# Scattered rows that carry two flags in place of their gate

### Which function is being tuned?

```python
def ffn(x, W1, W2, Wg, bg):                 # x: (2, 2048, 128), f32
    xf = x.reshape(b * n, d)
    logits = xf @ Wg + bg
    one_hot = jax.nn.one_hot(jnp.argmax(logits, axis=-1), e, dtype=x.dtype)
    h = jax.nn.gelu(jnp.einsum('td,edh->eth', xf, W1), approximate=True)
    y = jnp.einsum('eth,ehd->etd', h, W2)
    return jnp.einsum('etd,te->td', y, one_hot).reshape(b, n, d)

gb = (2 * (gb >= 0) - 1) * jnp.maximum(jnp.abs(gb), 0.25)
x = x + ga * attention(layernorm(x) * (1 + ca) + sa)
out = x + gb * ffn(layernorm(x) * (1 + cb) + sb)
```

### What was edited?

A row now holds no gate. It has two flags, of which the one of its batch element is 1, and so 264 numbers in place of 392. In `finish` VectorE makes the gate of a tile's rows from both gates and the flags, in two passes, the second of which waits for the first; the gating waits for the second. GpSimd no longer copies the gates into `row_buf` (two copies), and sets four flag columns at the start.

```diff
-ROW = 3 * C + 8
+ROW = 2 * C + 8
+TOKEN_AT, BATCH_AT = 2 * C, 2 * C + 1
...
+        gate_row = [sb(f"gate_row{n}", [P, C]) for n in range(2)]
...
+                for b in range(B):
+                    chain.link(nc.gpsimd.memset(meta[:, b, :, BATCH_AT + b], 1.0))
...
-            for n in range(2):
-                nc.gpsimd.tensor_copy(row_buf[n][:, :, 2 * C:3 * C].rearrange("p (b s) c -> p b s c", b=B),
-                                      mod_bc[:, :, 3, :].unsqueeze(2).broadcast_to([P, B, 2, C])
-                                      ).then_inc(gate_rows, 1)
...
             def route_scatter(r, t):
-                pool.wait_ge(gate_rows, 2)
...
             def finish(n, par, ring, bank, k):
+                if isinstance(n, int) and n == 0:
+                    dve.wait_ge(gates_ready, 1)
...
-                V.tensor_scalar(slot_token[ring][:], row[:, 3 * C:3 * C + 1], float(NO_TOKEN), None, ALU.add)
+                V.tensor_scalar(gate_row[par][:], mod_bc[:, FIRST, 3, :], row[:, BATCH_AT:BATCH_AT + 1], None, ALU.mult
+                                ).then_inc(gate_steps, 1)
+                V.tensor_scalar(slot_token[ring][:], row[:, TOKEN_AT:TOKEN_AT + 1], float(NO_TOKEN), None, ALU.add)
+                dve.wait_ge(gate_steps, 2 * n + 1)
+                V.scalar_tensor_tensor(out=gate_row[par][:], in0=mod_bc[:, LAST, 3, :],
+                                       scalar=row[:, BATCH_AT + 1:BATCH_AT + 2], in1=gate_row[par][:], op0=ALU.mult,
+                                       op1=ALU.add).then_inc(gate_steps, 1)
                 dve.wait_ge(down_mm, n + 1)
-                V.tensor_tensor(y_gated[par], down_bank[bank][:, 0:C], row[:, 2 * C:3 * C], ALU.mult
+                dve.wait_ge(gate_steps, 2 * n + 2)
+                V.tensor_tensor(y_gated[par], down_bank[bank][:, 0:C], gate_row[par][:], ALU.mult
                                 ).then_inc(gated_ready, 1)
```

More of the change, by code:

```diff
@@ L241, in build @@
             sem(n) for n in ("early_rows", "early_codes", "rows_ready", "codes_ready"))
-        tails_ready, closed, gate_rows = sem("tails_ready"), sem("closed"), sem("gate_rows")
+        tails_ready, closed, gate_steps = sem("tails_ready"), sem("closed"), sem("gate_steps")
         row_in = [sem(f"row_in{n}") for n in range(RING)]
@@ L343, in _ @@
             for n in range(2):
-                chain.link(nc.gpsimd.memset(row_buf[n][:, :, 3 * C:ROW], 0.0))
+                chain.link(nc.gpsimd.memset(row_buf[n][:, :, TOKEN_AT:ROW], 0.0))
                 meta = row_buf[n][:].rearrange("p (b s) r -> p b s r", b=B)
-                chain.link(nc.gpsimd.iota(meta[:, :, :, 3 * C], pattern=[[T, B], [P, 2]],
+                for b in range(B):
+                    chain.link(nc.gpsimd.memset(meta[:, b, :, BATCH_AT + b], 1.0))
+                chain.link(nc.gpsimd.iota(meta[:, :, :, TOKEN_AT], pattern=[[T, B], [P, 2]],
                                           base=-NO_TOKEN - n * 2 * P, channel_multiplier=1,
@@ L437, in rows_out @@
                 ready = n + 1 if isinstance(n, int) else pool.to_reg(n + 1)
-                pool.wait_ge(gate_rows, 2)
+                pool.wait_ge(gates_ready, 1)
                 pool.wait_ge(yrow_ready, ready)
@@ L774, in core_rows @@
                 if g:
-                    V.tensor_scalar(row_buf[g % 2][:, :, 3 * C], row_buf[g % 2][:, :, 3 * C], 4.0 * P, None, ALU.add)
+                    V.tensor_scalar(row_buf[g % 2][:, :, TOKEN_AT], row_buf[g % 2][:, :, TOKEN_AT], 4.0 * P, None, ALU.add)
             def core_x1(g):
```

### What does the profiler show before the change?

How to read it: one execution, slowest core, us unless ns; L and a number is a source line. 1 busy time by engine, 2 the same in 40 slices (tenths; PEclk the granted TensorE clock), 3 DMA queues, 4 the chain that set the end, 5 groups by cost and what they waited for, 6 DMA issues and landing times.

```text
span 264.3 us, 10876 instructions
## 1 busy us (share of the span) xinstructions
PE 221.0 (84%) x4167; PEld 173.2 (66%) x4167; DVE 194.8 (74%) x715; ACT 171.1 (65%) x365; POOL 120.4 (46%) x145
## 2 busy tenths in 40 slices
PE   0862699998999979999989973859999999999960
PEld 0541356666567556665656652649999899999960
DVE  2987348889899899898979999666799644545440
ACT  4259569689595893986948910416777677777710
POOL 7829910130460731805507328016657744546560
PEclk9996589999999999999999999777999999999997
DMA  6998000000020020210200202267837555545300
GB/s 173 302 369 240 2 1 5 2 2 5 31 98 5 33 94 6 86 42 33 96 4 33 96 2 91 74 179 233 228 112 265 150 152 134 142 129 143 99 4 0
DMA packets 17457, 25.75 MB, mean 97 GB/s; under 512 B 2748, under 2 KB 13118, under 8 KB 17411
## 3 DMA queue, kind: packets, MB, share of 16 engines
q1 hardware_dynamic: 13616, 16.12, 21.8%
q0 software_dynamic: 3360, 8.73, 9.2%
q10 hardware_dynamic: 434, 0.27, 0.6%
HBM read 14.78 MB, written 10.78 MB: 97 GB/s over the span
## 4 chain that ended last, share of the span: by engine, by line
PE 47%; DVE 25%; issue 11%; ACT 7%; SPq 3%; DMA 3%; POOLq 1%; POOL 1%; DVEq 0%
PE bank L1408 10%; PE bank L1417 9%; PE bank L1242 8%; DVE probs L747 6%; PE bank L1183 3%; ACT h_t L480 3%; DVE z_t L721 3%; PE bank L1295 2%; PE bank L1175 2%; PE bank L1280 2%; DVE k_t L714 2%; SPq L253 2%; ACT exp_q L491 2%; ACT relu_q L486 2%; DVE row_buf L839 2%
## 5 line engine op out<-in xcount | busy, mean ns | idle before, releaser
L440 POOL DMA_INDIRECT out_dram<-q_m,slot_token x39 | 39.4, 1010 | 29.3 <-DVE q_m L993 20.3
L393 POOL TENSOR_TENSOR guess<-var,minus_half 128x4 f32<-128x4 f32 x8 | 8.3, 1039 | 89.9 <-DVE var L803 89.9
L747 DVE TENSOR_TENSOR probs<-bank,causal 128x512 f32<-128x512 f32 x64 | 42.3, 682 | 7.5 <-PE bank L1242 7.5
L1408 PE MATMUL bank<-q_m 128*128 128x128 f32 x312 | 43.1, 283 | 0.2 <-ACT q_m L581 0.2
L1242 PE MATMUL bank<-q_m,k_t 64*64 64x256 f32 x512 | 37.7, 413 | 6.5 <-issue 4.2
L1417 PE MATMUL bank<-q_m,v_m 128*128 128x128 f32 x312 | 41.9, 279 | 0.0
L508 ACT ACTIVATE q_m<-q_t,slot_head 128x512 f32<-128x512 f32 x64 | 41.4, 710 | 0.2
L1408 PEld LDWEIGHTS bank<-q_m 128*128 128x128 f32 x312 | 39.7, 199 | 0.6 <-issue 0.6
L1417 PEld LDWEIGHTS bank<-q_m,v_m 128*128 128x128 f32 x312 | 38.8, 196 | 0.0
L410 POOL DMA_INDIRECT sorted_rows<-row_buf,slot_i x32 | 32.3, 1008 | 8.7 <-issue 7.2
L976 DVE COPY q_m<-w_all 128x512 f32 x39 | 17.0, 438 | 21.5 <-PE bank L1417 19.2
(11 more groups left out here) (211 smaller groups left out, 412.6 us busy)
## 6 DMA issues: line engine op xcount, KB each, us to landing
v_m<-sorted_rows SPq DMA_DIRECT2D x23, 196.0 KB, 2.4
x_all<-in_L_attn_x_dram SPq DMA_DIRECT2D x16, 128.0 KB, 4.3
w_all<-in_L_ffn_W_dram SPq DMA_DIRECT2D x1, 2048.0 KB, 9.3
probs<-sorted_rows SPq DMA_DIRECT2D x10, 196.0 KB, 3.3
sorted_rows<-zeros SPq DMA_DIRECT2D x8, 196.0 KB
q_m<-sorted_rows SPq DMA_DIRECT2D x6, 196.0 KB, 2.5
out_dram<-q_m,slot_token POOLq DMA_INDIRECT x39, 2.3
sorted_rows<-row_buf,slot_i POOLq DMA_INDIRECT x32
```

Source lines behind the costliest of these rows:

```text
L440: pool.indirect_dma_start(out_rows, bass.IndirectOffsetOnAxis(ap=slot_token[ring][:], axis=0), y_row[ring], None, bounds_check=B * T - 1, ...
L747: V.tensor_tensor(probs[:, s, b, part], score_bank[part][:].rearrange("p (n t) -> p n t", n=2), causal[:].rearrange("p a t -> p (a t)").un ...
L1408: last = mm(up_bank[par][:, j * P:(j + 1) * P], w1_cur[wbuf][:, j * P:(j + 1) * P], h_col[par], start=True, stop=True)
```

### How long did it take before?

| | |
|---|---|
| time, median of 3 (lowest to highest) | 269.63 us (265.21 to 270.05) |
| profiled execution: time, span | 266.05 us, 264.3 us |
| TensorE, VectorE, ScalarE, GpSimd busy | 84%, 74%, 65%, 46% |
| 195 to 200 us: VectorE busy of 5.00 us | 4.69 us |
| 230 to 240 us: TensorE, VectorE busy of 10.00 us | 10.00, 5.41 us |
| fetches of rows to the first ring (`v_m<-sorted_rows`) | 196.0 KB each, 2.4 us to landing |
| granted TensorE clock, mean | 0.948 |

### What was predicted before the run?

TensorE was taken to set the expert loop's pace at 1.89 us a tile. Early slots 1.3 + last tile 0.6 - first rows 0.3 = 1.6 us more, on 269.63 us before: about 271 us, between 266 and 275.

### What happened to the run time?

Run time went up by 2.1%.

| | before | after |
|---|---|---|
| time, median of 10 (lowest to highest) | 266.9 us (265.21 to 270.05) | 271.56 us (270.47 to 273.73) |
| profiled execution: time, span | 266.05 us, 264.3 us | 271.94 us, 270.2 us |
| TensorE, VectorE busy | 84%, 74% | 83%, 81% |
| bytes moved, all queues | 25.75 MB | 20.51 MB |
| chain that ended last: TensorE, VectorE | 47%, 25% | 29%, 41% |

The changed kernel is slower: the ratio to the kernel before is 1.0209, with a 95% interval of 1.0172 to 1.0246, so whether the loss exceeds 2% is not decided. (Ten runs of the kernel before have a median of 266.9 us; the first three, which stand ahead of the prediction, had 269.63 us.)

What follows compares the result with a forecast made beforehand.

Steps and rivals of the forecast that it cites:

- the likeliest case named: Whole kernel: time within 2% of the kernel before, chance 0.79; faster by over 2% had 0.06, slower by over 2% 0.15.
- The loop keeps TensorE's pace: Expert loop: with the passes VectorE needs 1.6 us a tile, under TensorE's 1.89, so the loop is not slowed.
- The rival in which VectorE exceeds TensorE's slot: Expert loop: passes cost 1.0 us a tile, VectorE needs 2.0 against 1.89; about 278 us; slower by over 2%: 0.15.
- The last tile pays 0.6 us: Kernel's end: the last tile's passes stand behind the wait for the last product, so the end moves by 0.6 us.
- The early slots: Slots 1 to 8: 0.6 us each, 4.8 us, some 2 us absorbed; slot 11's weights late, TensorE 1.8 us late.
- 2 us of the eight slots' delay: Slots 1 to 8: some 2 us of VectorE's added 4.8 us falls into its waits for TensorE.
- 0.5 us comes back at the first late row: TensorE's row wait at 210.56: 0.50 us was waited anyway, so 1.3 us of its 1.8 us lateness is left.
- 1.2 was allowed: Tails, at 194.06 before: perhaps 1.2 us later, but with smaller transfers the late row arrives about when TensorE does.
- The first rows land 0.3 us earlier: Start of the expert stage: its first rows may land 0.3 us earlier, taking 0.3 us off the sum.

### Why was the prediction right about the place and wrong about the size?

The main cause: the two gate passes add 0.71 us to each of VectorE's slots, and in slots 0 to 8 VectorE has no time for them, because between those slots it also routes the last group and writes the late table. (In the trace before, that work took 6.7 us of VectorE between 191.15 and 201.06; this is read from the timeline, and no run took the work out.) TensorE waits for it twice there: 1.21 us for the one-hot table and 2.11 us for slot 11's weights. With the passes in slots 0 to 8 alone the kernel took 270.6 us (1.016 of the kernel before); in slots 9 to 17 alone 265.91 us (0.9976); in the loop's slots 18 to 38 alone 266.25 us (1.0011); in none 265.07 us (0.9969); in all 271.56 us (1.0209).

**The predicted time hit by luck.** 271 us was forecast and 271.56 measured, but the forecast was a sum of 1.6 us on a time before of 269.63 us (three runs). Ten runs put that at 266.9 us, so the medians lie 4.7 us apart, three times the forecast change. Whether the likeliest case named, a change within 2%, came is not decided: the kernel is 2.1% slower (1.7 to 2.5%).

**The loop keeps TensorE's pace: right.** Forecast was 1.6 us of VectorE a slot under TensorE's 1.89. It took 1.72 us without a wait, and TensorE went from slot 19 to slot 37 in 34.23 us against 34.02 before. The rival in which VectorE exceeds TensorE's slot and the kernel takes 278 us is refuted.

**The last tile pays 0.6 us: the size nearly, the reason not.** From the start of the last two down products to the last output's issue it took 0.76 us longer. The reason named was that the passes of the last tile stand behind the wait for its product. In the program they stand ahead of that wait, and in the trace after there was no such wait: VectorE, with no more weights to copy, took 1.31 us from one tile to the next at the end (first passes at 256.82, 258.13, 259.44 and 260.75). Before, such a tile without a wait took it 0.58 us (251.25 to 251.83). So VectorE gated the last tile 1.09 us behind the end of TensorE's last product (260.43 to 261.52), against 0.03 before, and from there to GpSimd's last issue it was 1.48 us, against 1.78 before.

**The early slots: the place was right, and this is the step that failed most.** The estimate made TensorE 1.8 us late by slot 11, all of it at the weights of slot 11; it was 1.29 us at the one-hot table, which the prediction did not name, and 2.27 at the weights, 3.56 us together. Two terms were mis-sized. A slot with its passes took VectorE 1.71 us (gate pass at 187.63 to gate pass at 189.34) where a slot before took 1.00, so the passes cost 0.71 us and not 0.6. And the prediction let 2 us of the eight slots' delay fall into waits that VectorE had before. But slot 11's copy started 4.93 us later, of 8 x 0.71 = 5.7 us added and 0.29 us by which VectorE entered slot 1 later; so only about 1 us net was absorbed. Of the waits before, only the 1.32 us ahead of 190.21 lay inside the busy run; the 2.29 us ahead of 182.19 came before it, and could only take up slot 0's passes.

**The price of a pair of passes.** Durations alone do not give it: the first pass took 0.28 us and the second 0.35, but from the first pass to the gating was 0.77 us in the loop (224.38 to 225.15), because the second pass waits for the first and the gating for the second. Before, token to gating was 0.07 us (201.06 to 201.13), so the pair adds 0.70 us. On the first pass, "VectorE: DVE Perf Modes" of the Trainium skill, in Mode 2×_2P, says that an f32 `tensor_scalar` can run at two elements a cycle while an operation on two tensors cannot. This trace bears that out only in part: at 128x128 the durations are alike, 0.28 us for the first pass and 0.29 for the closing addition of two tensors, but the operation behind the first pass started after 0.19 us (224.38 to 224.57) and the one behind the addition after 0.28 (225.47 to 225.75).

**0.5 us comes back at the first late row: wrong.** In the changed kernel's trace TensorE came late, and the row was there, so that wait went. The row was late too: the tails (the ends of the experts' runs, which the zeros behind them wait for) came 2.54 us later (194.06 to 196.60) where 1.2 was allowed, and the row was asked for 4.46 us later (207.61 to 212.07). With the passes in slots 0 to 17 alone TensorE still waited 0.3 us for it. And from slot 11 to slot 19 TensorE took 1.06 us longer than before, not 0.5 us less. In the changed kernel's trace this is a granted clock of 0.58 and 0.57 between 208 and 212 us, right behind the 2.11 us wait; means of a stretch that lies mostly at 1.2 GHz. With the passes in slots 0 to 17 alone the clock stayed at 1.00 there, and the stretch still took 16.90 us. There TensorE waited for rows, and later rows are fetched only after VectorE has finished slots: slot 21's rows were asked for at 220.42, after VectorE's last operation on slot 15, and TensorE waited for them until 222.54. So VectorE's lateness can reach TensorE by different waits; in these two traces it cost the same.

Whether the low clock adds to the typical time is open: it followed the 2.1 us wait in two of the four kernels that have it. In the changed kernel's twelve executions on record the mean granted clock went from 0.923 to 0.945; the five at 0.943 and above have a median of 271.49 us and the other seven one of 271.94, a difference within their spread. "TensorE: Matmul & The Clock Gate" of the Trainium skill, in Part 1, says that the count of slow matmuls at a kernel's start differs between runs of one kernel. No run here shows the count at the start; the means just given show only that one kernel's clock differs from execution to execution.

**The first rows land 0.3 us earlier: not seen.** TensorE's idle time ahead of the first slot was 2.77 us after and 2.76 before. With rows of 392 numbers again and all passes it was 271.63 us against 271.56. The 1.08 us by which slot 0's down product came later in the changed kernel's trace is no cost of the smaller rows and flags: with no passes, and the same rows and flags, it came at 179.78 us, before the 180.32 of the kernel before, and by slot 5 only 0.30 us of the 1.08 was left.

### What carries over to other kernels?

Ask of an engine that is not the bottleneck where it runs without a gap, not how busy it is on average. Before, VectorE waited about 0.88 us in a loop slot, and passes in 21 of them cost about 1.2 us in all (266.25 us against 265.07 with none, with intervals that overlap); the same passes among its table work, 5.7 us in eight slots, made TensorE 3.56 us late. Price a dependent pair by the distance from its first start to the consumer's start, and count only idle time that lies after the backlog begins.

Fewer bytes are not by themselves less time: 5.24 MB fewer (25.75 to 20.51) bought nothing measurable here. In the changed kernel's trace TensorE came later than the rows; with rows of 392 numbers it waited 1.1 us for one, and the time was the same (271.63 us against 271.56).

### What was not expected of the hardware?

A wait of 2.1 us on TensorE was followed by a low granted clock in two traces (0.58 and 0.50 between 208 and 210 us) and by none in two others (1.00), with nearly the same work around it. In two slots behind the wait that is 1.6 us: 5.50 us in the changed kernel against 3.86 with the passes in slots 0 to 17 alone. From slot 11 to slot 19 the two took 16.95 and 16.90 us, so a low clock seen in a single profiled execution need not be what the time is lost to.
